# Four bias-and-relu steps of a loop divided between VectorE and ScalarE, each pair with a PSUM bank and a semaphore of its own

## The chip, the cores and the metric

The kernel runs on one core of one Trainium2 chip. The metric is device time in microseconds (us) of one execution; the time quoted is the median of several executions. A profiled execution gives the trace that is read below. Engines are named as the profile names them: PE is TensorE (PEld its weight loads, PEldq or PEq its sequencer), DVE is VectorE, ACT is ScalarE (ACTq its sequencer), POOL is GpSimd and SP is SyncE.

## The reference, cut to what matters

A block of windowed and latent attention over x of shape (4, 512, 128), a layer norm, and then a mixture of experts with a layer norm. The change lies in the second part:

```python
h = jnp.mod(x_flat[:, :2].sum(axis=1).astype(jnp.int32), 8)
sel = jnp.stack([h, jnp.mod(h + 1, 8)], axis=1)          # two neighbouring experts of each row
...
y = jnp.maximum(x_flat @ W1e + b1e, 0.0) @ W2e + b2e     # 128 -> 512 -> 128, for each expert
out += (any(sel == e) / 2) * y
x = layernorm(x + out)
```

## The kernel before, in words

The attention works through 16 tiles of 128 rows (until about 135 us of the trace). Each finished row is scattered by its first expert into a table `groups` in DRAM, so that rows of one expert lie together. The second part then works on tiles of 128 rows that all have the same pair of experts e and e + 1. The first five tiles (FULL = 5) are written out one by one. The next eleven are the turns of one loop, `Fori(FULL, last)`, which stands once in each engine's program and is kept together by semaphores alone. What is left of each expert (up to 40 rows) comes behind the loop, in "slots".

Each engine works through its own program in order. A turn of the loop, as TensorE does it (L1633 to L1649; all matmuls are fp32, and each shows as two weight loads and two matmuls):

- `up` with w1a: four chunks c = 0 to 3 of expert e's hidden layer into bank bA, then semaphore `up_a`. It waits for the transposed rows `xsT` (`xT_out`) and for `w1a_ok`.
- `up` with w1b: four chunks for expert e + 1 into bank bB, then `up_b`.
- down, first half (L1642): four chunks of `ha` into bank bL, each behind its own count of `relu`.
- `columns`: the transpose of the next tile's rows (L1503), then `xT_up`.
- down, back half (L1648): four chunks of `hb`, each behind its own count of `relu_b`; then `down`, and the branch back to the loop's head (L1632).

ScalarE (L862 to L881) waits for `up_a`, does four relus bA to `ha` (L867), reads the next expert's number from a table into a register (L371), and then makes four copies in SBUF that bring the next tile's weights into place: `w1a` (L872), `w1b` behind `up_b` (L875), `w2a` behind `half_down` (L878), `w2b` behind `down` (L881).

VectorE (L1230 to L1249) waits for `up_b`, does four relus bB to `hb` (L1236), copies `xsT` for the next turn (L1207), and then finishes the layer norm of the tile before: `yo` (L1201) may be written only when the store of the one before has landed. Behind that come `xb` (L1244), `y` (L1249), the moments (L1189, L1192) and the loop's branch. GpSimd stores `yo` with an indirect DMA (L654).

Banks: bA, bB and bX lie in the tensors that the profile calls bS; bT is a bank of its own, used in the attention, for one of the three tail transposes ahead of the loop (L1628, copied out by ScalarE at L852, semaphore `tail_out`) and for a sum behind the loop. It is idle within the loop.

Of the kernel before, what the change touches and what calls it, by code (L numbers as in the profile page):

```python
# [6 lines left out]
ACT = mybir.ActivationFunctionType  # L7
# [6 lines left out]
P = 128  # L14
# [4 lines left out]
def bass_windowed_latent_attention_hash_moe(  # L19
# [13 lines left out]
    FC = F // P  # L33
# [11 lines left out]
    FULL = (EARLY * P - E * (P - 1) + P - 1) // P  # L45
# [4 lines left out]
    TT = -(-E // GT)  # L50
# [6 lines left out]
    with ExitStack() as ctx:  # L57
        def sb(name, shape, dt=F32):
            return ctx.enter_context(nc.sbuf_tensor(name, shape, dt))

        def bank(name, dt=F32):
            return ctx.enter_context(nc.psum_tensor(name, [P, 512], dt))

        def sem(name):
            return ctx.enter_context(nc.semaphore(name))
# [13 lines left out]
        half = sb("half", [P, 2])  # L79
# [91 lines left out]
        w1a, w1b, w2a, w2b = (sb(n, [P, F]) for n in ("w1a", "w1b", "w2a", "w2b"))  # L171
# [3 lines left out]
        hb = sb("hb", [P, FC, P])  # L175
# [20 lines left out]
        bS = [ctx.enter_context(nc.psum_tensor(f"bS{j}", [P, 1024], F32)) for j in range(2)]  # L196
        own = [bS[j][:].rearrange("p (z c) -> p z c", c=256)[:, 0:4:3, :] for j in range(2)]
        bT = bank("bT")
        bV = bank("bV")
# [2 lines left out]
        rT, rM, aT, wO = (bL[:, i * P:(i + 1) * P] for i in range(4))  # L202


        bA, bB, bX, bY = bS[0][:, 0:512], bS[0][:, 512:1024], bS[1][:, 0:512], bV
        slot_sum = [bS[1][:, 512:1024], bV, bT]
        slot_turn = [bJ, bT, bS[1][:, 512:1024]]
        slot_back = [bJ, bL, bJ]
# [63 lines left out]
        tail_out = sem("tail_out")  # L272
# [26 lines left out]
        up_b = sem("up_b")  # L299
        relu = sem("relu")  # L300
        relu_b = sem("relu_b")
        down = sem("down")
        f_out = sem("f_out")
        biased = sem("biased")
# [52 lines left out]
        def load_bound(eng):  # L357
            return load_table(eng, bound_table, [0], table_ok, LAST, FULL + 1)[0]
# [5 lines left out]
        def first_expert(eng, name):  # L364
            kept_expert = eng.alloc_register(name)
            eng.reg_mov(kept_expert, load_table(eng, table[:, 0, :], [1], table_ok, E - 1)[0])
            return kept_expert
# [337 lines left out]
        def _(act):  # L705
# [153 lines left out]
            last = load_bound(act)  # L859
            act.wait_ge(f_in, 32 * (E + 1))  # L860
            kept_expert = first_expert(act, "act_expert")
            with act.Fori(FULL, last) as k:  # L862
                e = act.snap(kept_expert, min_val=0, max_val=E - 1)
                act.wait_ge(up_a, k + 1)
                act.wait_ge(full_ok, 1)
                for c in range(FC):
                    nc.scalar.activation(ha[:, c, :], bA[:, c * P:(c + 1) * P], ACT.Relu,  # L867
                                         bias=bias_of(e)(c)).then_inc(relu, 1)
                after = load_next(act, k)
                act.reg_mov(kept_expert, after)  # L870
                act.wait_ge(full_ok, 1)
                nc.scalar.copy(w1a[:], w1v[:, bass.ds(after * F, F)]).then_inc(w1a_ok, 1)  # L872
                act.wait_ge(up_b, k + 1)
                act.wait_ge(full_ok, 1)
                nc.scalar.copy(w1b[:], w1v[:, bass.ds(after * F + F, F)]).then_inc(w1b_ok, 1)  # L875
                act.wait_ge(half_down, k + 1)
                act.wait_ge(full_ok, 1)
                nc.scalar.copy(w2a[:], w2v[:, bass.ds(after * F, F)]).then_inc(w2a_ok, 1)  # L878
                act.wait_ge(down, k + 1)
                act.wait_ge(full_ok, 1)  # L880
                nc.scalar.copy(w2b[:], w2v[:, bass.ds(after * F + F, F)]).then_inc(w2b_ok, 1)  # L881

            for i, e in enumerate(ORDER):
# [4 lines left out]
                for c in range(FC):  # L888
                    nc.scalar.activation(h[:, c, 0:2 * TS], src[:, c * 2 * TS:(c + 1) * 2 * TS], ACT.Relu,
                                         bias=bias_at(e)(c)).then_inc(slot_relu, 1)  # L890

        @block.vector
        def _(dve):
# [18 lines left out]
            for c in range(2):  # L912
                h = slice(64 * c, 64 * c + 64)
                last = nc.vector.memset(Vx[h, :, :, :, 2 * HD + c:2 * HD + c + 1], 1.0)
# [227 lines left out]
            for t in range(T + 3):  # L1142
                b, k = divmod(t, KT_)
# [79 lines left out]
                finish(finished)  # L1223
                finished += 1

            dve.sem_inc(relu_b, FULL * FC)
            dve.sem_inc(xb_ok, FULL)
            last1 = load_table(dve, bound_table, [1], table_ok, LAST - 1, FULL)[0]
            kept_expert = first_expert(dve, "dve_expert")
            with dve.Fori(HEAD, last1) as last:  # L1230
                k = last + 1
                e = dve.snap(kept_expert, min_val=0, max_val=E - 1)
                dve.wait_ge(up_b, k + 1)
                dve.wait_ge(down, k)
                for c in range(FC):
                    nc.vector.tensor_scalar(hb[:, c, :], bB[:, c * P:(c + 1) * P],  # L1236
                                            b1c[:, bass.ds(e * FC + FC + c, 1)], 0.0, ALU.add, ALU.max).then_inc(relu_b, 1)
                column_copy(k + 1)
                dve.wait_ge(out_in, last * 16)
                dve.wait_ge(rs_ok, k)  # L1240
                finish(FULL - 1)
                dve.wait_ge(kept, k * 16 + 16)
                dve.wait_ge(y_ok, k)
                nc.vector.scalar_tensor_tensor(xb[:], b2f[:, bass.ds(e * D, D)], 0.5, xrow[:, bass.ds(k * XW, D)],  # L1244
                                               ALU.mult, ALU.add).then_inc(xb_ok, 1)
                dve.reg_mov(kept_expert, load_next(dve, k))
                dve.wait_ge(down, k + 1)
                dve.wait_ge(xb_ok, k + 1)
                nc.vector.scalar_tensor_tensor(y2[:, FULL - 1, :], bL[:, 0:D], 0.5, xb[:], ALU.mult,  # L1249
                                               ALU.add).then_inc(y_ok, 1)  # L1250
                moments(k, FULL - 1)
# [41 lines left out]
        def _(pe):  # L1293
# [208 lines left out]
                    pe.wait_ge(xT_out, k)  # L1502
                    nc.tensor.transpose(bX[:, 0:P], xs[:], ident[:]).then_inc(xT_up, 1)  # L1503

            def up(bank_of, k, w, done):
                pe.wait_ge(xT_out, k + 1)
                for c in range(FC):
                    last = mm(bank_of(c)[:, c * P:(c + 1) * P], w[:, c * P:(c + 1) * P], xsT[:], start=True, stop=True)  # L1508
                last.then_inc(done, 1)

# [96 lines left out]
            for j in range(FULL):  # L1607
# [14 lines left out]
                if j == FULL - 2:  # L1622
                    last = load_bound(pe)
# [5 lines left out]

            pe.wait_ge(summed, T)  # L1630
            pe.wait_ge(first_in, 64)
            with pe.Fori(FULL, last) as k:  # L1632
                pe.wait_ge(w1a_ok, k + 1)  # L1633
                up(lambda c: bA, k, w1a, up_a)
                pe.wait_ge(w1b_ok, k + 1)
                up(lambda c: bB, k, w1b, up_b)
                pe.wait_ge(y_ok, k)
                pe.wait_ge(w2a_ok, k + 1)
                by_act = k * FC + FULL * FC
                for c in range(FC):  # L1640
                    pe.wait_ge(relu, by_act + c + 1)
                    i = mm(bL[:, 0:D], ha[:, c, :], w2a[:, c * P:(c + 1) * P], start=(c == 0), stop=False)  # L1642
                i.then_inc(half_down, 1)
                columns(k + 1)
                pe.wait_ge(w2b_ok, k + 1)
                for c in range(FC):
                    pe.wait_ge(relu_b, k * FC + c + 1)
                    i = mm(bL[:, 0:D], hb[:, c, :], w2b[:, c * P:(c + 1) * P], start=False, stop=(c == FC - 1))  # L1648
                i.then_inc(down, 1)  # L1649

# [99 lines left out]
```

## Time and profile before

| what | value |
|---|---|
| median of 3 executions | 236.63 us (236.63 to 238.31) |
| the profiled execution | 237.75 us, of which the trace spans 235.8 us |
| mean granted clock of TensorE over the span | 0.964 of full |
| busy: PE, DVE, ACT | 88%, 61%, 59% of the span |
| the loop | from about 166 us to 212.7 us of the trace, 11 turns |

The span is the stretch between the first and the last instruction in the trace; the 1.95 us beside it lie around it and are not shown. A row of a trace timeline gives start and duration in us, the engine, the line, the operation with its output and inputs, and in brackets how long the engine had been idle before it and what ended that.

### The profile page before, as it was taken

Reading aid. Unit: us, or ns where it says so; the run is one execution under the profiler, and the core shown is the slowest. Engines: PE = TensorE matmul, PEld = TensorE weight load, DVE = VectorE, ACT = ScalarE, POOL = GpSimd, SP = SyncE. Lnnn points to the kernel's source line nnn. Section 1 sums busy time; section 2 is a strip of 40 time slices with the busy share of each in tenths; the row PEclk is TensorE's granted clock in tenths of the full one; section 3 lists DMA queues with packets and bytes.
Section 4 is the critical chain, followed back from the end, with each engine's and each line's share of the span. In section 5 each row is a group of like instructions: output and inputs, shape, how many; then the busy total and the mean of one; then the engine's idle time right before and its main releaser. Section 6 shows DMA issues by size and latency. Waiting matters only on the chain.

```text
span 235.8 us, 11051 instructions
## 1 busy us (share of the span) xinstructions
PE 206.6 (88%) x4113; PEld 169.6 (72%) x4113; DVE 144.4 (61%) x520; ACT 138.2 (59%) x383; POOL 112.3 (48%) x208
## 2 busy tenths in 40 slices
PE   7879999999998999969998959992999999999910
PEld 3446668867777667857777749992899999999900
DVE  7955438786867857748888824761365756662230
ACT  3535567765666647735667216671577878788600
POOL 6485034751744246761565640647245454455161
PEclk9979999999999999999999997999799999999995
DMA  3231120033312331233010174453121121210000
GB/s 100 59 92 49 49 96 3 4 93 92 90 19 83 92 102 28 78 103 105 16 39 16 44 227 145 160 164 108 27 57 45 45 56 45 56 33 15 14 10 13
DMA packets 19162, 15.76 MB, mean 67 GB/s; under 512 B 2526, under 2 KB 15752, under 8 KB 19120
## 3 DMA queue, kind: packets, MB, share of 16 engines
q1 hardware_dynamic: 17712, 12.79, 19.2%
q0 software_dynamic: 1120, 2.25, 3.0%
q8 instruction: 30, 0.49, 0.9%
q10 hardware_dynamic: 288, 0.13, 0.2%
q14 instruction: 12, 0.10, 0.1%
HBM read 12.38 MB, written 2.80 MB: 64 GB/s over the span
## 4 chain that ended last, share of the span: by engine, by line
PE 69%; issue 8%; DVE 6%; SPq 5%; DMA 4%; ACT 3%; POOL 1%; DVEq 1%; POOLq 0%; ACTq 0%
PE bS L1508 9%; PE bT L1451 8%; PE bS L1394 4%; PE bV L1466 4%; PE bS L1419 4%; PE bL L1648 4%; PE bJ L1370 3%; PE bL L1642 3%; PE bS L1433 2%; PE bL L1558 2%; SPq L353 2%; PE bV L1474 2%; PE bS L1401 2%; PE bS L1666 2%; PE bJ L1327 2%
## 5 line engine op out<-in xcount | busy, mean ns | idle before, releaser
L778 ACT COPY PTs<-bT 128x512 f32<-128x512 f32 (+3 forms) x48 | 25.9, 539 | 18.1 <-PE bT L1451 18.0
L1451 PE MATMUL bT<-ident,Pr 128*128 128x128 f32 x168 | 27.1, 277 | 0.3 <-issue 0.3
L587 POOL TENSOR_SCALAR rstd<-mv 128x1 f32<-128x1 f32 x16 | 3.8, 237 | 42.8 <-DVE mv L1010 42.8
L1451 PEld LDWEIGHTS bT<-ident,Pr 128*128 128x128 f32 x168 | 19.5, 141 | 5.4 <-issue 4.2
L603 POOL DMA_INDIRECT groups<-x,pos x16 | 16.6, 1040 | 13.9 <-DVE pos L1060 10.6
L765 ACT ACTIVATE Pr<-bS 128x512 f32<-128x512 f32 x32 | 20.1, 629 | 3.0 <-PE bS L1433 2.9
L965 DVE TENSOR_REDUCE mx<-bS 128x8 bf16<-128x512 f32 x32 | 21.4, 677 | 0.0
L654 POOL DMA_INDIRECT out<-yo,idx x12 | 12.6, 1050 | 14.0 <-DVE yo L1201 12.2
L970 DVE TENSOR_REDUCE mx<-bS 128x8 bf16<-128x128 f32 (+3 forms) x16 | 7.8, 491 | 18.4 <-issue 13.0
L1236 DVE TENSOR_SCALAR hb<-bS,b1c 128x128 f32<-128x128 f32 x44 | 12.4, 343 | 9.4 <-PE bS L1508 7.3
L741 ACT COPY Vx<-bJ 64x256 f32<-64x256 f32 x32 | 12.0, 374 | 9.1 <-PE bJ L1370 8.9
L867 ACT ACTIVATE ha<-bS,b1c 128x128 f32<-128x128 f32 x44 | 12.5, 368 | 7.5 <-PE bS L1508 7.5
L1466 PE MATMUL bV<-Vx,PTs 128*32 128x18 f32 x1024 | 15.2, 186 | 0.5 <-issue 0.3
L1466 PEld LDWEIGHTS bV<-Vx,PTs 128*32 128x32 f32 x1024 | 12.4, 111 | 3.6 <-issue 3.4
L1370 PE MATMUL bJ<-wvg,xT 128*32 128x64 f32 (+1 forms) x512 | 12.2, 228 | 2.7 <-issue 2.4
L1508 PE MATMUL bS<-xsT,w1a 128*128 128x128 f32 x88 | 13.1, 295 | 0.8
L593 POOL TENSOR_SCALAR x<-y,mv,rstd 128x128 f32<-128x128 f32 x15 | 12.7, 845 | 1.7
L1508 PEld LDWEIGHTS bS<-xsT,w1a 128*128 128x128 f32 x88 | 11.4, 203 | 2.4 <-issue 2.4
L1508 PE MATMUL bS<-xsT,w1f 128*128 128x128 f32 x80 | 12.0, 302 | 0.8 <-issue 0.8
L1648 PE MATMUL bL<-w2b,hb 128*128 128x128 f32 x88 | 12.1, 280 | 0.6 <-DVE hb L1236 0.6
L379 POOL TENSOR_TENSOR Kx<-KT,slot 128x512 f32<-128x512 f32 x12 | 12.4, 1038 | 0.0
L1419 PE MATMUL bS<-GKx,GQT 128*128 128x256 f32 (+1 forms) x48 | 11.7, 352 | 0.7 <-POOL GKx L572 0.7
(305 smaller groups left out, 557.4 us busy)
## 6 DMA issues: line engine op xcount, KB each, us to landing
w_s<-in_L_ffn_W SPq DMA_DIRECT2D x18, 256.0 KB
w1f<-in_L_ffn_W SPq DMA_DIRECT2D x10, 256.0 KB, 2.7
xrow<-groups SPq DMA_DIRECT2D x16, 64.5 KB, 2.0
x_tok<-in_L_attn_x SPq DMA_DIRECT2D x4, 256.0 KB, 3.5
xs<-groups SPq DMA_DIRECT2D x12, 64.0 KB
groups<-padrows SPq DMA_DIRECT2D x1, 516.0 KB, 5.3
b2r<-in_L_ffn_b SPq DMA_DIRECT2D x1, 512.0 KB, 3.6
groups<-x,pos POOLq DMA_INDIRECT x16, 2.8
```

Of the source, the lines that this page charges most:

```text
L593: nc.gpsimd.tensor_scalar(x1[:, t, 0:D], y[:, q, :], mv[:, q, 0:1], rstd[:, q, :], ALU.subtract, ALU.mult).then_inc(ln_done, 1)
L603: nc.gpsimd.indirect_dma_start(seg, bass.IndirectOffsetOnAxis(ap=pos[:, t:t + 1], axis=0), x1[:, t, :], None).then_inc(done, 16)
L654: nc.gpsimd.indirect_dma_start(rows_out, bass.IndirectOffsetOnAxis(ap=idx[:], axis=0), yo[:, FULL - 1, :], None, bounds_check=T * P - 1, o ...
L765: nc.scalar.activation(Pr[:, t % 2, j, :].rearrange("p (z c) -> p z c", z=2), own[j], ACT.Exp, scale=SCALE).then_inc(exped[j], 1)
L778: nc.scalar.copy(PTs[:, j, 0:m, :], bT[:, 0:m * P].rearrange("p (c q) -> p c q", c=m)).then_inc(turned_out, 1)
L965: nc.vector.tensor_reduce(mx[:, j, :].rearrange("p (z h) -> p z h", z=2), own[j].rearrange("p z (h k) -> p z h k", h=4), AX.X, ALU.max).th ...
L1370: last = mm(bJ[r * W:(r + 1) * W, at:at + wide], xT[:, b % 2, w:w + W], wvg[:, c, 0:wide], start=True, stop=True)
L1419: last = mm(bS[0][:, 256 + m * P:256 + (m + n) * P], GQT[:, b % 2, k * P:(k + 1) * P], GKx[:, b % 2, m:m + n, :, :].rearrange("p m h l -> ...
L1451: last = nc.tensor.transpose(bT[:, c * P:(c + 1) * P], Pr[:, t % 2, j, c * P:(c + 1) * P], ident[:])
L1466: last = mm(bV[i * W:(i + 1) * W, a * PW:(a + 1) * PW], PTs[:, j, c, i * W:(i + 1) * W], Vx[:, q, i, a, :], start=True, stop=True)
L1508: last = mm(bank_of(c)[:, c * P:(c + 1) * P], w[:, c * P:(c + 1) * P], xsT[:], start=True, stop=True)
L1648: i = mm(bL[:, 0:D], hb[:, c, :], w2b[:, c * P:(c + 1) * P], start=False, stop=(c == FC - 1))
```

## The change

The back half's relus are divided. TensorE writes chunks 0 and 1 of the second `up` into bB as before and posts a new semaphore `up_b_half` behind them; chunks 2 and 3 go into bank bT (`bB2`), and `up_b` comes behind the last one. VectorE waits for `up_b_half` and does chunks 0 and 1 only. ScalarE does chunks 2 and 3, with `relu_back` as semaphore, between its copies of `w1a` and `w1b`. TensorE's last two down chunks wait for `relu_back`. Since bT holds a tail transpose ahead of the loop, TensorE waits for all three tail copies (`tail_out`) before it enters the loop.

```diff
-        bA, bB, bX, bY = bS[0][:, 0:512], bS[0][:, 512:1024], bS[1][:, 0:512], bV
+        bA, bB, bX, bY, bB2 = bS[0][:, 0:512], bS[0][:, 512:1024], bS[1][:, 0:512], bV, bT
...
+            act.sem_inc(relu_back, FULL * FC // 2)
+            act.sem_inc(up_b_half, FULL)
             with act.Fori(FULL, last) as k:
...
                 nc.scalar.copy(w1a[:], w1v[:, bass.ds(after * F, F)]).then_inc(w1a_ok, 1)
                 act.wait_ge(up_b, k + 1)
                 act.wait_ge(full_ok, 1)
+                for c in range(FC // 2, FC):
+                    nc.scalar.activation(hb[:, c, :], bB2[:, c * P:(c + 1) * P], ACT.Relu,
+                                         bias=bias_of(e + 1)(c)).then_inc(relu_back, 1)
                 nc.scalar.copy(w1b[:], w1v[:, bass.ds(after * F + F, F)]).then_inc(w1b_ok, 1)
...
-                dve.wait_ge(up_b, k + 1)
+                dve.wait_ge(up_b_half, k + 1)
                 dve.wait_ge(down, k)
-                for c in range(FC):
+                for c in range(FC // 2):
                     nc.vector.tensor_scalar(hb[:, c, :], bB[:, c * P:(c + 1) * P],
...
-            def up(bank_of, k, w, done):
+            def up(bank_of, k, w, done, half=None):
                 pe.wait_ge(xT_out, k + 1)
                 for c in range(FC):
+                    if c == FC // 2 and half is not None:
+                        last.then_inc(half, 1)
...
             pe.wait_ge(first_in, 64)
+            pe.wait_ge(tail_out, TT)
             with pe.Fori(FULL, last) as k:
...
-                up(lambda c: bB, k, w1b, up_b)
+                up(lambda c: bB2 if c >= FC // 2 else bB, k, w1b, up_b, up_b_half)
...
-                    pe.wait_ge(relu_b, k * FC + c + 1)
+                    if c < FC // 2:
+                        pe.wait_ge(relu_b, k * (FC // 2) + c + 1)
+                    else:
+                        pe.wait_ge(relu_back, by_back + c - FC // 2 + 1)
```

Where the new steps stand on ScalarE, before, from the last front relu to the end of the turn (a row is one instruction; ISA and REGISTER_ALU are register steps of the sequencer, in brackets the semaphores waited for):

```order
L867 ACTIVATE ha<-bS,b1c 128x128
L371 ISA
L371 TENSOR_LOAD table
L371 ISA x2
L872 ISA [waits full_ok]
L872 COPY w1a<-w_s 128x512
L875 ISA [waits full_ok,up_b]
L875 COPY w1b<-w_s 128x512
L878 REGISTER_ALU [waits full_ok,half_down]
L878 COPY w2a<-w_s 128x512
```

The same stretch of ScalarE in the changed kernel (its lines are numbered a few higher):

```order
L871 ACTIVATE ha<-bS,b1c 128x128
L373 ISA
L373 TENSOR_LOAD table
L373 ISA x2
L876 ISA [waits full_ok]
L876 COPY w1a<-w_s 128x512
L880 ISA [waits full_ok,up_b]
L880 ACTIVATE hb<-bT,b1c 128x128
L880 ISA
L882 ISA
L882 COPY w1b<-w_s 128x512
L885 REGISTER_ALU [waits full_ok,half_down]
```

Two relus have come in behind the copy of `w1a`; `w1b` and all that follows it stand two relus later.

The end of a turn on TensorE before, from the next tile's transpose to the branch:

```order
L1503 MATMUL bS<-ident,xs 128x128 [waits xT_out,tile_in]
L1647 REGISTER_ALU [waits w2b_ok]
L1648 MATMUL bL<-w2b,hb 128x128 [waits relu_b]
...
L1632 REGISTER_ALU
L1632 COMPARE_AND_BRANCH
```

And in the changed kernel:

```order
L1510 MATMUL bS<-ident,xs 128x128 [waits xT_out,tile_in]
L1659 ISA [waits w2b_ok]
L1662 MATMUL bL<-w2b,hb 128x128 [waits relu_b]
L1659 REGISTER_ALU
L1662 MATMUL bL<-w2b,hb 128x128 [waits relu_back] x2
L1642 REGISTER_ALU
L1642 COMPARE_AND_BRANCH
```

The last two chunks now wait for ScalarE's count, and two register steps between chunks are gone. Ahead of the loop, its entering branch reads `[waits first_in,summed]` before and `[waits tail_out,first_in,summed]` now.

## Rows read from the trace of the kernel before

**Rows 1.** The page, part 1: busy time of each engine.

```profile
PE 206.6 (88%) x4113; PEld 169.6 (72%) x4113; DVE 144.4 (61%) x520; ACT 138.2 (59%) x383; POOL 112.3 (48%) x208
```

**Rows 2.** Chain of waits, turn's end (start us, us, what).

```profile
191.71 0.89 PE bL L1648 x8
192.60 0.07 issue
192.67 2.02 PE bS L1508 x16
```

**Rows 3.** Windows: busy us by engine, granted PE clock, DMA share, GB/s.

```profile
180.58:212.70 32.12, 31.58 (x265) 30.36 (x265) 20.31 (x81) 27.17 (x64) 16.02 (x32) 1.00 0.16 46
```

**Rows 4.** Timeline of PEld, one steady turn; last row from a narrow window.

```profile
188.62 0.97 PEld L1508 LDWEIGHTS bS<-xsT,w1a 128*128 128x128 f32 x8 [0.23 <-issue]
...
191.44 0.97 PEld L1648 LDWEIGHTS bL<-w2b,hb 128*128 128x128 f32 x8
192.64 0.97 PEld L1508 LDWEIGHTS bS<-xsT,w1a 128*128 128x128 f32 x8 [0.23 <-issue]
...
192.11 0.30 PEld L1648 LDWEIGHTS bL<-w2b,hb 128*128 128x128 f32 x2
```

**Rows 5.** Timeline of DVE in the same turn.

```profile
190.93 1.12 DVE L1236 TENSOR_SCALAR hb<-bS,b1c 128x128 f32<-128x128 f32 x4 [0.86 <-PE bS L1508]
191.98 0.28 DVE L1207 COPY xsT<-bS 128x128 f32<-128x128 f32 x1
```

**Rows 6.** Line L1632, PE's sequencer, 192.05 to 192.7 us: ns min/median/max, start.

```profile
L1632 PEldq COMPARE_BRANCH  x1: 207/207/207, 192.2 to 192.2; - x1
L1632 PEldq FUSED_REGOPS  x1: 41/41/41, 192.5 to 192.5; - x1
```

**Rows 7.** Timeline of ACT in the same turn.

```profile
189.92 1.14 ACT L867 ACTIVATE ha<-bS,b1c 128x128 f32<-128x128 f32 x4 [0.61 <-PE bS L1508]
191.06 0.62 ACT L872 COPY w1a<-w_s 128x512 f32 x1
191.58 0.61 ACT L875 COPY w1b<-w_s 128x512 f32 x1
...
192.71 0.62 ACT L881 COPY w2b<-w_s 128x512 f32 x1
```

**Rows 8.** Timeline of ACT ahead of the loop: a copy, then two relus.

```profile
164.08 0.27 ACT L795 COPY xsT<-bS 128x128 f32<-128x128 f32 x1 [4.61 <-PE bS L1503]
164.24 0.63 ACT L790 ACTIVATE hb<-bS,b1c 128x128 f32<-128x128 f32 x2
```

**Rows 9.** Timeline, DVE and PEld in the loop's first and third turn.

```profile
170.31 1.13 DVE L1236 TENSOR_SCALAR hb<-bS,b1c 128x128 f32<-128x128 f32 x4 [1.67 <-issue]
170.71 1.07 PEld L1648 LDWEIGHTS bL<-w2b,hb 128*128 128x128 f32 x8 [0.79 <-DVE hb L1236]
...
172.06 0.97 PEld L1508 LDWEIGHTS bS<-xsT,w1a 128*128 128x128 f32 x8 [0.28 <-issue]
...
178.86 1.13 DVE L1236 TENSOR_SCALAR hb<-bS,b1c 128x128 f32<-128x128 f32 x4 [0.44 <-issue]
179.27 1.07 PEld L1648 LDWEIGHTS bL<-w2b,hb 128*128 128x128 f32 x8 [0.31 <-DVE hb L1236]
180.58 0.52 PEld L1508 LDWEIGHTS bS<-xsT,w1a 128*128 128x128 f32 x4 [0.24 <-issue]
```

**Rows 10.** Chain of waits, the store ahead of the third turn.

```profile
173.02 3.21 DMA out<-yo,idx
```

**Rows 11.** Windows around the loop's entry, as rows 3.

```profile
160.95:164.36 3.41, 0.64 (x5) 0.63 (x5) 0.00 (x0) 0.28 (x2) 2.78 (x4) 1.00 0.25 68
164.36:167.77 3.41, 3.22 (x16) 3.02 (x15) 0.56 (x2) 1.27 (x6) 0.00 (x0) 0.50 0.21 58
```

**Rows 12.** Timeline at the loop's entry, PEld and ACT.

```profile
166.17 1.75 PEld L1508 LDWEIGHTS bS<-xsT,w1a 128*128 128x128 f32 x8
166.57 0.23 ACT L852 COPY xTt<-bS 128x80 f32<-128x80 f32 x1
```

More of the change, by code:

```diff
@@ L301, in bass_windowed_latent_attention_hash_moe @@
         relu_b = sem("relu_b")
+        relu_back = sem("relu_back")
+        up_b_half = sem("up_b_half")
         down = sem("down")
@@ L1224, in _ @@
                 finished += 1
-            dve.sem_inc(relu_b, FULL * FC)
+            dve.sem_inc(relu_b, FULL * FC // 2)
             dve.sem_inc(xb_ok, FULL)
@@ L1639, in _ @@
                 by_act = k * FC + FULL * FC
+                by_back = k * (FC // 2)
                 for c in range(FC):
```

## The prediction

> **What bounds the kernel now.** The page comes first: PE is busy 88% of the span and DVE and ACT near 60% [rows 1], so an edit that takes work from VectorE is worth only what TensorE waits for VectorE. The chain of waits shows where. Through the loop it runs on PE alone; at the end of each turn stand the back half of the down matmuls, a short "issue" and the next turn's first matmuls [rows 2]. From 180.58 to 212.70 there are 8 turns in 32.12 us, 4.02 us each, with PE busy 31.58 us at full clock [rows 3]. Read so, TensorE is the bound and the relus cost nothing.
>
> The weight loads tell it more exactly. From 188.62 to 191.44 the 25 loads of both ups, the front half and the transpose start, 0.11 us each, and from 191.44 the back half goes on at that pitch; its last chunk (the last two loads) starts at 192.11. But the next turn starts at 192.64, after 0.23 us of idle, not at 192.11 + 2 x 0.11 = 192.33 [rows 4]. In that gap PE's sequencer runs the branch: 207 ns from 192.2 and a register step at 192.5 [rows 6]. It reaches the branch only when it has let the last chunk go, and that chunk waits for VectorE's fourth relu, which ends at 190.93 + 1.12 = 192.05 [rows 5], 0.06 before the chunk. So there is a ring: second `up` ends, four relus (1.12), 0.06, the last chunk, 0.53 from there to the next turn (192.11 to 192.64), and on to the second `up`. A later last relu lengthens each turn by as much; an earlier one would put the branch under running matmuls. The whole forecast is when the last relu ends now.
>
> **The steady turns.** VectorE's pair would end about 0.5 us earlier than its fourth relu did, and starts earlier still. That is worth nothing as long as ScalarE's pair ends later. ScalarE begins the front relus at 189.92, ends them at 191.06, starts the copy of `w1a` at once and `w1b` at 191.58 [rows 7]. The new pair takes the place of `w1b`, so it starts at 191.58 (`up_b` is past by then, since VectorE had already started at 190.93 on it). Its length is that of a pair behind a copy elsewhere in this kernel, 0.63 us; the copy there of 0.27 us was followed after 0.16, so operations of ScalarE overlap by about 0.1 from copy to relu as from copy to copy [rows 8]. End: 191.58 + 0.63 = 192.21. With the same 0.06 and 0.53 the next turn starts at 192.21 + 0.06 + 0.53 = 192.80 instead of 192.64: 0.16 us later. The ring then runs through ScalarE (first `up`, front relus, `w1a`, the pair, last chunk, branch), each turn starts where the one before put it, and nothing gives the 0.16 back. 8 turns x 0.16 = **+1.3 us**.
>
> The rest of ScalarE's queue fits: `w1b`, `w2a` and `w2b` move behind the pair by 0.52 or so; `w2b` would start near 193.2, end near 193.8, and the next front relus are due at 189.92 + 4.18 = 194.10. TensorE needs `w1b` 8 loads into the next turn, at 193.7, and gets it at 192.7. VectorE's copy of `xsT` may come forward from 191.98; it was not what the turn waited for.
>
> The Trainium skill (ScalarE: Activation LUTs, "What ACT_TABLE_LOAD costs") gives an ACTIVATE with a per-partition bias 280 ns and 0.833 ns an element, and an overlap of about 93 ns; by that a pair of 128 elements is 0.68 us, not the row's 0.63, and the 8 turns would cost 0.4 us more. The row is of this very operation, so it stands.
>
> **The first three turns.** In turns one and three VectorE is late for other reasons, and TensorE waited for its first relu 0.79 and 0.31 us [rows 9]. In the third turn that lateness comes from the stores: `yo` waits for the landing of the last store, 3.21 us [rows 10], and the change doesn't touch it. The first relu stays at 178.86, the first chunk at 179.27. But the second relu ends at 178.86 + 0.26 + 0.34 = 179.46 (0.26 is a relu's pitch, (1.13 - 0.34) / 3, with 0.34 for one), the second chunk starts at 179.52, and 6 more loads at 0.11 follow: 180.19. ScalarE's pair, in step with its own late start, lets the last chunk go near 179.65, so the branch ends about 180.18, under the matmuls. The fourth turn then starts at 180.19, not 180.58 [rows 9]: **-0.39 us**. The same happens in the first turn (171.8 for 172.06), but the third turn's wait swallows it.
>
> **The loop's entry.** TensorE now waits for the last tail copy, which ends at 166.57 + 0.23 = 166.80, and only then takes the branch that had run under the tail transposes: with 0.06 and 0.53 as above it starts at about 167.4 instead of 166.17 [rows 12]. Part of that is given back because the granted clock is 0.50 there, until 167.77 [rows 11], and the first eight loads take 1.75 us [rows 12] where they take 0.97 later [rows 4]: the front half is done some 0.6 us later. That is less than the 0.79 us for which TensorE then waited for VectorE's first relu, at 170.31, which hangs on VectorE's own register loads [rows 9]. I cost it at nothing; its cover is those 0.79 us and, behind them, the 0.31 us of the third turn. Uncovered it would be 0.6. One semaphore more on TensorE and two register steps fewer are bounded by 0 and 2 x 0.03 us a turn, and I take 0.
>
> **Sum.** +1.3 - 0.4 = +0.9 us. The profiled execution took 237.75 us, of which 1.95 lie around the span, and would take 238.6; the median of the runs is 1.1 us lower than that execution, 236.63, and the shift is the same, so **237.5 us**. A difference under 1%, 2.4 us, is about what a measurement of this kernel cannot tell from no change; so the forecast is no change that is told apart, on the slow side.
>
> **Rivals.**
> *The pair is off the ring.* TensorE's loads run without a break through the back half, so the turn may be TensorE's own 4.02 us with a branch that always costs 0.3. Then only the third turn's gain stays: 236.63 - 0.39 = 236.2. Against it: the last chunk starts 0.06 after the fourth relu ends, just as the first does in turns one and three where the wait is plain (170.31 + 0.34 = 170.65 to 170.71). 12%.
> *Faster.* Were ScalarE's pair done by about 191.8, the branch would run under the matmuls and a turn start at 192.33 instead of 192.64: 8 x -0.31 - 0.4 = -2.9, 233.7 us. It needs the pair 0.4 us earlier than the copy of `w1a` lets it go. 5%.
> *Slower, ScalarE without overlap.* At 191.06 the copy of `w1a` starts exactly when the last front relu ends [rows 7], no overlap. The sequencer's table load stands between these two, which explains it. If it is the change of operation instead, the pair starts when `w1a` ends, 191.06 + 0.62 = 191.68, and if its two relus, with a bias address each, don't overlap either, it takes 2 x 0.37: end 192.42, 0.21 later again. A turn is 0.37 longer than before: 8 x 0.37 - 0.4 = +2.6, 239.2 us. It is decided at 0.35 a turn, where the sum passes 1%. Against it are rows 8. 11%.
> *Slower, the clock.* TensorE did 0.64 us of work in the 3.41 us before 164.36, and its clock fell to 1.2 GHz until 167.77 [rows 11]. The change takes about 1 us of work out of that slow stretch. If the clock then stays low for as long again, to 171.2, the front half ends about 1.2 us later than with a rise on time, the third turn's stores start some 0.7 us later because `yo` stands behind the copy of `xsT`, and all that follows does: +0.9 + 0.7, 238.2 us. The Trainium skill (TensorE: Matmul & The Clock Gate, "What's actually happening") says that the clock is throttled by default and that activity releases it, which speaks for this rival, since the edit takes activity away there; the trace agrees as far as it goes, the clock fell after the idle stretch and rose after the busy one. Against it, most of the work ahead of the rise stays. 8%.
>
> **How the numbers follow.** The forecast as summed, 62%: its own bounds are 0.10 to 0.22 a turn (0.06 either way for how the pair sits on the copy), 237.0 to 238.0. Off the ring 12%, faster 5%, no overlap 11%, the clock 8%, and 2% for anything else. Chances: faster by over 1% 0.05; slower by over 1% 0.11, of which the no-overlap rival holds nearly all; within 1% 0.84. The range 236.0 to 239.2 takes in all but the fast rival and half of the slow one, with the spread of the runs (236.63 to 238.31 before) on top.
>
> **What would show it.** In the profile after: turns of about 4.18 us in the steady stretch; ScalarE's pair starting 0.52 after the copy of `w1a`, and PE idle at the back half, put down to ACT; VectorE's `hb` group at half its count with idle in front of it larger; the fourth turn starting about 0.4 us sooner after the first relu of the third; TensorE entering the loop near 167.4 with the first relu of VectorE still at 170.31; and everything up to 166 us as before. Turns of 4.02 or less would say that the ring is not where I put it; turns of 4.38, that ScalarE doesn't overlap. The forecast is wrong as a whole if ScalarE reaches its pair at another time than the end of `w1a` less 0.1.

## The result, and the profile after

The changed kernel takes 240.31 us (median of 10 executions, 237.76 to 242.43); the kernel before, timed beside it, 236.63 us (10 executions, 235.18 to 240.7). The ratio is 1.0124 with a 95% interval of 1.0074 to 1.0175, so the change costs 2.9 us of 236.63. The forecast was 237.5 us in a range up to 239.2; 236.63 x 1.0124 = 239.6 lies above that range too. (The ratio leaves disturbed executions out, which is why it is below that of the two medians.)

The profiled execution took 239.98 us with a span of 238.0 us, against 235.8 before. What lies ahead of the loop differs by more than half a microsecond from trace to trace, so both traces are counted here from one event, the load for the transpose of the loop's first rows, to the start of the fourth turn, and from there to the first matmul behind the loop. First the windows of the kernel before (columns as in rows 3):

```profile
163.71:180.58 16.87, 15.82 (x111) 14.61 (x111) 8.45 (x32) 11.17 (x30) 6.28 (x13) 0.90 0.16 44
180.58:212.63 32.05, 31.51 (x264) 30.30 (x264) 20.24 (x81) 27.10 (x64) 16.02 (x32) 1.00 0.16 46
```

The same two stretches of the changed kernel:

```profile
163.00:181.30 18.30, 17.43 (x111) 16.56 (x111) 7.32 (x26) 12.32 (x36) 6.04 (x13) 0.75 0.14 40
181.30:214.85 33.55, 32.96 (x264) 31.20 (x264) 17.50 (x64) 30.52 (x81) 16.07 (x32) 1.00 0.16 45
```

Together they are 51.85 us for 48.92, 2.93 more, about as much as the measured difference: 1.43 us up to the fourth turn, 1.50 us in the eight turns behind it. (The spans differ by only 2.2 us, since the stretch ahead of the first of these loads was 0.71 us shorter in the changed kernel's trace, 163.00 for 163.71.) These are two single executions, and below it shows that such an agreement with the medians is partly chance. The mean granted clock of the first stretch fell from 0.90 to 0.75.

One steady turn, which answers to rows 4, 5 and 7. Weight loads of the changed kernel (the last row from a narrow window):

```profile
189.64 0.97 PEld L1517 LDWEIGHTS bS<-xsT,w1a 128*128 128x128 f32 x8 [0.24 <-issue]
...
192.46 1.11 PEld L1662 LDWEIGHTS bL<-w2b,hb 128*128 128x128 f32 x8
193.81 0.97 PEld L1517 LDWEIGHTS bS<-xsT,w1a 128*128 128x128 f32 x8 [0.23 <-issue]
...
193.27 0.30 PEld L1662 LDWEIGHTS bL<-w2b,hb 128*128 128x128 f32 x2
```

ScalarE and VectorE in that turn:

```profile
190.94 1.14 ACT L871 ACTIVATE ha<-bS,b1c 128x128 f32<-128x128 f32 x4 [0.34 <-PE bS L1517]
192.08 0.62 ACT L876 COPY w1a<-w_s 128x512 f32 x1
192.60 0.62 ACT L880 ACTIVATE hb<-bT,b1c 128x128 f32<-128x128 f32 x2
193.12 0.61 ACT L882 COPY w1b<-w_s 128x512 f32 x1
...
191.50 0.61 DVE L1243 TENSOR_SCALAR hb<-bS,b1c 128x128 f32<-128x128 f32 x2 [0.56 <-PE bS L1517]
192.77 0.29 DVE L1214 COPY xsT<-bS 128x128 f32<-128x128 f32 x1 [0.65 <-PE bS L1510]
```

VectorE is through with its pair at 192.11, more than a microsecond ahead of ScalarE. ScalarE's pair starts 0.52 us behind the start of the copy of `w1a` and ends at 193.22; the last chunk goes 0.05 later, at 193.27, and the next turn 0.54 after that. The back half's loads take 1.11 us where they took 0.97, and the turn is 4.17 us long. The groups of the changed kernel over the eight turns name the wait, small as it looks:

```profile
L1662 PE MATMUL bL<-w2b,hb 128*128 128x128 f32 x64 | 9.9, 292 | 0.0
...
L1662 PEld LDWEIGHTS bL<-w2b,hb 128*128 128x128 f32 x64 | 8.6, 189 | 0.5 <-ACT hb L880 0.2
```

The loop's entry answers to rows 12 and 9. Weight loads of the changed kernel:

```profile
163.00 0.18 PEld L1510 LDWEIGHTS bS<-ident,xs 128*128 128x128 f32 x1 [4.53 <-DMA xs<-groups]
...
165.40 0.23 PEld L1637 LDWEIGHTS bS<-ident,xt 80*128 80x128 f32 x1
166.64 1.78 PEld L1517 LDWEIGHTS bS<-xsT,w1a 128*128 128x128 f32 x8 [1.01 <-issue]
...
170.01 1.83 PEld L1653 LDWEIGHTS bL<-w2a,ha 128*128 128x128 f32 x8
171.72 0.23 PEld L1510 LDWEIGHTS bS<-ident,xs 128*128 128x128 f32 x1
171.93 1.08 PEld L1662 LDWEIGHTS bL<-w2b,hb 128*128 128x128 f32 x8
172.93 0.97 PEld L1517 LDWEIGHTS bS<-xsT,w1a 128*128 128x128 f32 x8
```

Its last tail copy on ScalarE, and VectorE's first relus of the loop:

```profile
166.00 0.23 ACT L854 COPY xTt<-bS 128x80 f32<-128x80 f32 x1
...
169.88 0.61 DVE L1243 TENSOR_SCALAR hb<-bS,b1c 128x128 f32<-128x128 f32 x2 [1.80 <-PE bS L1517]
```

The front down matmuls of the same turn in the kernel before:

```profile
168.79 1.07 PEld L1642 LDWEIGHTS bL<-w2a,ha 128*128 128x128 f32 x8
```

Between the last tail transpose and the first turn TensorE is idle for 1.01 us. The weight loads of the front down matmuls then take 1.83 us, where the kernel before had 1.07 in this turn. A window over that stretch shows the clock at 0.50 throughout:

```profile
161.91:172.15 10.24, 8.41 (x38) 7.99 (x39) 1.91 (x7) 4.38 (x15) 2.97 (x5) 0.50 0.15 41
```

Before, the low stretch ended at 167.77 after 3.41 us [rows 11]. Here it lasts 10.24, and it began earlier, 1.1 us ahead of the first rows' load at 163.00, where before it began 0.7 us behind it. VectorE's first relus of the loop came at 169.88, two microseconds ahead of TensorE's need at 171.93: TensorE no longer waited for VectorE but was late itself.

### The profile page after: what moved, and what is told of

Read it like the earlier page. It is cut to its first block, busy times and chain, and to the rows that moved or that the text cites. A ratio compares the mean times of both kernels' runs of the same rounds, so it can differ in the third digit from the quotient of the medians.

```text
span 238.0 us, 11030 instructions
## 1 busy us (share of the span) xinstructions
PE 207.7 (87%) x4113; PEld 170.9 (72%) x4113; DVE 142.2 (60%) x498; ACT 143.3 (60%) x405; POOL 112.7 (47%) x208
## 4 chain that ended last, share of the span: by engine, by line
PE 71%; SPq 9%; issue 8%; DVE 5%; ACT 3%; POOL 1%; DMA 1%; ACTq 0%; POOLq 0%; DVEq 0%
PE bS L1517 8%; PE bT L1458 8%; PE bL L1662 5%; PE bL L1653 5%; PE bV L1473 4%; PE bS L1401 4%; SPq L355 4%; PE bS L1426 4%; PE bJ L1377 3%; PE bS L1440 3%; PE bL L1567 2%; PE bT L1517 2%; PE bS L1408 2%; PE bV L1481 2%; PE bS L1680 2%
## 5 line engine op out<-in xcount | busy, mean ns | idle before, releaser
L1458 PE MATMUL bT<-ident,Pr 128*128 128x128 f32 x168 | 27.6, 281 | 0.3 <-issue 0.2
L1662 PE MATMUL bL<-w2b,hb 128*128 128x128 f32 x88 | 13.4, 291 | 0.0
L1653 PE MATMUL bL<-w2a,ha 128*128 128x128 f32 x88 | 12.8, 292 | 0.0
L802 ACT COPY attT<-bL 128x128 f32<-128x128 f32 x16 | 4.3, 266 | 14.1 <-PE bL L1558 14.1
```

What stands on the lines that cost most here:

```text
L1458: last = nc.tensor.transpose(bT[:, c * P:(c + 1) * P], Pr[:, t % 2, j, c * P:(c + 1) * P], ident[:])
```

## The experiments

All times are of the whole kernel, each against the kernel before on the same chip. The trace of each is read as above.

**The entry wait alone.** The kernel before, with this:

```diff
             pe.wait_ge(first_in, 64)
+            pe.wait_ge(tail_out, TT)
             with pe.Fori(FULL, last) as k:
```

> The kernel before, with one line of the change alone: TensorE waits for the three tail copies before it enters the loop. Turns stay at 4.02 us in every theory. Theory A (the entry wait costs through the clock): the gap of about 1 us that stood ahead of the loop in the changed kernel's profile appears here too, TensorE's granted clock stays at 0.50 for more than one stretch of 3.4 us around the entry in at least some executions, the fourth turn starts 1 to 2 us later counted from the last tail copy, and the time is 1 to 3 us above the kernel before. Theory B (my prediction: the wait is covered by VectorE's lateness in the first turn): the fourth turn starts no later, and the time is within 0.3 us of the kernel before.

Only 6 executions were had (median 238.62 us; before 236.21), too few for an interval. In the trace the eight turns took 32.05 us as before, the stretch up to the fourth turn 17.35 for 16.87, and the low clock lasted 6.83 us instead of 3.41. It was run again:

> The kernel before with the entry wait alone once more, for an interval, since the first time gave too few comparable executions. By the first run's trace, where the fourth turn started 0.5 us later and a second low stretch of the clock showed: 0.5 to 1.5 us above the kernel before, mean clock about 0.01 lower. By the covered-wait theory: no difference in either.

Median 239.01 us against 237.42, ratio 1.0083 (1.005 to 1.0116): 2.0 us for one wait. The windows of this run:

```profile
162.85:181.13 18.28, 17.42 (x111) 16.62 (x112) 8.57 (x32) 11.27 (x30) 5.95 (x12) 0.75 0.15 39
181.13:213.31 32.18, 31.57 (x265) 30.34 (x265) 20.27 (x81) 27.14 (x65) 16.02 (x32) 1.00 0.18 47
```

And its weight loads at the entry:

```profile
166.49 1.78 PEld L1508 LDWEIGHTS bS<-xsT,w1a 128*128 128x128 f32 x8 [1.01 <-issue]
...
169.86 1.83 PEld L1643 LDWEIGHTS bL<-w2a,ha 128*128 128x128 f32 x8
```

It has the changed kernel's picture up to the fourth turn, with none of the rest of the change: the same gap of 1.01, the same 1.78 and 1.83, clock 0.75, 18.28 us for 18.30. The covered-wait theory, mine, is out: the wait alone costs time. How much of it the clock takes is less sure than one trace makes it look. In the first run's trace the fourth turn came 0.5 us later, in the second's 1.4, and the low clock had begun 0.2 us behind the first rows in the one and 1.1 us ahead of them in the other (table below), which is no part of the edit.

Of the executions without a trace only the time and the mean clock over the whole span were kept, and that mean doesn't settle it. I had expected it about 0.01 lower; its median is 0.96 here and in the kernel before beside it. It mixes the entry with low stretches elsewhere: the trace of the kernel before has two more of 3.41 us ahead of the loop, from 14.17 and from 140.47 us, and the trace of this run has none between 10 us and the loop's first rows but the one that reaches into the loop.

**The changed kernel without it.** The wait stands inside the loop, where it is long past:

```diff
-            pe.wait_ge(tail_out, TT)
             with pe.Fori(FULL, last) as k:
...
                 pe.wait_ge(w1b_ok, k + 1)
+                pe.wait_ge(tail_out, TT)
                 up(lambda c: bB2 if c >= FC // 2 else bB, k, w1b, up_b, up_b_half)
```

> The changed kernel with the wait for the tail copies moved into the loop, ahead of the second up, where it is long past; nothing else is changed. Theory A (entry wait and clock): no idle at the entry, the clock is back at full as in the kernel before in most executions, the third turn's gain of 0.3 to 0.4 us shows, turns stay at 4.17 us: about 0.9 us above the kernel before, so 2 us or more below the changed kernel. Theory B (the time comes from the turns alone or from something else of the change): no more than 0.5 us below the changed kernel.

Median 238.54 us against 236.21, ratio 1.0105 (1.0064 to 1.0147), while the changed kernel has 1.0124 (1.0074 to 1.0175). The intervals overlap, so the times alone don't show what the move brought; the expected 2 us didn't show in them. By the time this kernel is 2.5 us above the kernel before, at least 1.5 by its interval, where my forecast without any cost at the entry was 0.9. The profiled execution was the fastest of the twelve (235.77 us), so its trace can't speak for that median. What it shows of the two stretches:

```profile
160.55:177.02 16.47, 16.37 (x111) 15.59 (x112) 7.05 (x26) 12.18 (x36) 6.04 (x13) 0.82 0.16 43
177.02:210.56 33.54, 32.98 (x265) 31.18 (x265) 17.66 (x65) 30.49 (x81) 16.03 (x32) 1.00 0.16 45
```

The eight turns are as in the changed kernel (33.54 for 33.55). The first stretch is 1.83 us shorter than there and 0.40 shorter than before. That looks like the gain at the third turn which I had forecast at 0.39, but it is a sum of four differences: 0.14 more up to the loop (2.60 for 2.46 us), then turns of 5.51, 4.18 and 4.18 us for 5.89, 4.05 and 4.47. The third turn itself gained 0.29. Low clock lasted 6.83 us, though, not 3.41 as I had expected. It had begun 0.8 us before the first rows came, where in the kernel before it began 0.7 us after.

**The gap filled.** The changed kernel, with work that nobody reads in the gap:

```diff
+            for _ in range(5):
+                mm(bL[:, 0:256], spare[:, 0:P], spare[:, 0:256], start=True, stop=True)
             pe.wait_ge(tail_out, TT)
             with pe.Fori(FULL, last) as k:
```

> The changed kernel with five idle-filling bf16 matmuls (128x256, their output is never read) on TensorE ahead of the wait for the tail copies, so that TensorE is busy in the 1 us gap at the loop's entry; the wait and the branch behind it stay. Theory A (the gap costs through the clock): the clock comes back to full after one low stretch as in the kernel before, the mean clock rises by 0.01 or so, the fourth turn starts 1 us or more sooner counted from the last tail copy, 1 to 2 us below the changed kernel. Theory C (the gap costs by its own length, through the order of the waits in the first turns): the time stays within 0.5 us of the changed kernel.

The unaltered changed kernel ran beside it:

> The changed kernel unaltered, so that the filled one of this call has it beside it on the same chip. Every theory: 2 to 4 us above the kernel before, mean granted clock about 0.95 where the kernel before has 0.96 or more.

Unaltered: 240.21 us against 238.12, ratio 1.021 (1.0083 to 1.0336); its trace repeats the first one, 18.43 and 33.56 us, clock 0.74 in the first of these stretches. The mean over its span is 0.962, not the 0.95 that I had expected. Filled: 239.39 us, ratio 1.0151 (1.0002 to 1.03). The time can't tell these two apart. Windows and entry of the filled one:

```profile
162.97:179.88 16.91, 16.01 (x116) 14.53 (x117) 6.83 (x25) 12.25 (x36) 6.03 (x13) 0.90 0.15 41
```

```profile
165.42 0.93 PEld L1642 LDWEIGHTS bL<-spare 128*128 128x128 bf16 x5
166.41 1.23 PEld L1517 LDWEIGHTS bS<-xsT,w1a 128*128 128x128 f32 x8
...
168.45 1.01 PEld L1655 LDWEIGHTS bL<-w2a,ha 128*128 128x128 f32 x8
169.38 0.14 PEld L1510 LDWEIGHTS bS<-ident,xs 128*128 128x128 f32 x1
169.97 1.00 PEld L1664 LDWEIGHTS bL<-w2b,hb 128*128 128x128 f32 x8 [0.44 <-DVE hb L1243]
```

The wait is still there and the loop is entered as late after the tail transposes (166.41, 1.19 us behind the last one's load at 165.22; 1.24 in the changed kernel). But the clock was low for one stretch of 3.41 us, the front down matmuls took 1.01 us, and the wait for VectorE is back, 0.44 us of the cover that I had counted on. The stretch is 1.4 us shorter than the changed kernel's. The same late entry therefore cost little where the clock was up soon, which speaks for the clock and against the gap's own length. The 1.4 us aren't the fillers' alone, though: here the low clock began 0.5 us behind the first rows, in the changed kernel 1.1 us ahead of them. Nearest to it in that is the first run of the entry wait alone, with the gap unfilled and the low clock from +0.2 us, where it lasted 6.83 us. The eight turns behind took 33.81 us in the filled kernel, 0.26 more than in the changed one.

**The idle time ahead of the loop filled.** The kernel before, with fillers where TensorE waits for the loop's first rows:

```diff
                 else:
+                    for _ in range(30):
+                        mm(bL[:, 0:256], spare[:, 0:P], spare[:, 0:256], start=True, stop=True)
                     columns(FULL)
```

> The kernel before with 30 idle-filling bf16 matmuls (128x256, output never read) on TensorE in the 4.3 us in which it waits for the loop's first rows, just ahead of the loop. If TensorE's clock falls because of that idle time, the low stretch at 164 us is gone, and what stands behind it on TensorE (tail transposes, front of the first turn) is shorter by about 1.5 us; but the first turn waits for VectorE at 170.31 and the third for the stores, so I expect no more than 0.5 us off the time. If the first turns are bounded by TensorE after all, 1 us or more.

238.24 us against 238.12, ratio 1.0047 (0.9973 to 1.0121): no difference. In the trace the low stretch is gone and the fourth turn comes 0.98 us sooner, which is more than I expected and isn't found again in the time. Windows of this run, from its first rows to the fourth turn:

```profile
165.10:180.99 15.89, 14.25 (x111) 13.13 (x112) 8.46 (x32) 11.10 (x30) 6.39 (x13) 1.00 0.17 45
```

Almost half of the 0.98 lies in the third turn, which took 4.04 us for 4.47. Here `yo` waited for no store and the back half for no relu:

```profile
176.66 0.35 DVE L1201 TENSOR_SCALAR yo<-y,mv,rstd 128x128 f32<-128x128 f32 x1
...
179.79 0.97 PEld L1650 LDWEIGHTS bL<-w2b,hb 128*128 128x128 f32 x8
```

The two runs with the entry wait alone have third turns of 4.03 and 4.08 us. All three have VectorE's four relus as in the kernel before, so the 0.31 us of rows 9, on which the forecast gain rests, belong to the execution that was profiled and not to every one.

**ScalarE's pair first.** The wait inside, and the pair ahead of the copy of `w1a`:

```diff
                                          bias=bias_of(e)(c)).then_inc(relu, 1)
+                act.wait_ge(up_b, k + 1)
+                for c in range(FC // 2, FC):
+                    nc.scalar.activation(hb[:, c, :], bB2[:, c * P:(c + 1) * P], ACT.Relu,
+                                         bias=bias_of(e + 1)(c)).then_inc(relu_back, 1)
                 after = load_next(act, k)
...
-                act.wait_ge(up_b, k + 1)
...
-                for c in range(FC // 2, FC):
-                    nc.scalar.activation(hb[:, c, :], bB2[:, c * P:(c + 1) * P], ACT.Relu,
-                                         bias=bias_of(e + 1)(c)).then_inc(relu_back, 1)
```

> As the run with the wait inside the loop, but ScalarE does its two back relus ahead of the copy of w1a instead of behind it. If the last relu and the branch behind it are on the ring, the pair ends about 0.5 us earlier, the branch runs under the matmuls, and turns fall from 4.17 to 3.7 to 3.8 us (ScalarE's own work of a turn, about 3.75, may then set them): 2 to 3 us below the kernel before. If the turn is TensorE's own 4.02 with a branch that always costs 0.3, turns are 4.02 and the time is within 0.5 us of the kernel before.

234.21 us against 236.21, ratio 0.9914 (0.9878 to 0.995): 2.0 us below the kernel before. The windows:

```profile
164.26:180.37 16.11, 15.49 (x110) 14.37 (x111) 6.81 (x25) 11.78 (x35) 5.95 (x13) 0.89 0.16 44
180.37:211.16 30.79, 30.79 (x267) 30.57 (x265) 17.79 (x66) 29.89 (x81) 16.12 (x33) 1.00 0.18 49
```

The eight turns take 30.79 us for 33.54 with the pair behind the copy and 32.05 before; a steady one takes 3.81. The idle time before the first `up` is gone: PE is busy all of the second window. (This execution took 236.28 us, more than the median, but the same edit with fillers, below, has 30.79 us again.) ScalarE too has hardly any idle time left in a turn:

```profile
200.93 1.13 ACT L871 ACTIVATE ha<-bS,b1c 128x128 f32<-128x128 f32 x4
201.94 0.64 ACT L875 ACTIVATE hb<-bT,b1c 128x128 f32<-128x128 f32 x2
202.66 0.62 ACT L880 COPY w1a<-w_s 128x512 f32 x1
```

**The banks without the sharing.** Two banks, two semaphores, all four relus on VectorE, the wait inside:

```diff
-                dve.wait_ge(up_b, k + 1)
+                dve.wait_ge(up_b_half, k + 1)
...
                 for c in range(FC):
+                    if c == FC // 2:
+                        dve.wait_ge(up_b, k + 1)
-                    nc.vector.tensor_scalar(hb[:, c, :], bB[:, c * P:(c + 1) * P],
+                    nc.vector.tensor_scalar(hb[:, c, :], (bB if c < FC // 2 else bB2)[:, c * P:(c + 1) * P],
```

> The bank split without the sharing: the back half is written to two banks with a semaphore each, and VectorE does all four relus, starting at the half; ScalarE is as in the kernel before, the wait for the tail copies is inside the loop. If the ring runs through the fourth relu, that relu ends about 0.45 us earlier, the branch is hidden and turns are 3.7 to 3.8 us: 2 to 3 us below the kernel before. If the ring isn't there: 4.02 us turns, within 0.5 us of the kernel before.

235.88 us against 236.21, ratio 1.0016 (0.9974 to 1.0058): no difference in time, where I had expected 2 to 3 us. Its trace:

```profile
163.42:180.22 16.80, 16.04 (x111) 14.76 (x112) 8.45 (x32) 11.19 (x30) 6.10 (x13) 0.90 0.16 43
180.22:210.72 30.50, 30.47 (x265) 30.07 (x265) 21.01 (x81) 27.14 (x64) 16.05 (x32) 1.00 0.18 49
```

The eight turns are 1.55 us shorter than before (3.71 to 3.74 and 3.89 to 3.90 us in turn), so the ring did run through VectorE's fourth relu, and an earlier start of the relus gives back the branch. That this isn't in the time is open; one trace is one execution.

**Three and one.** As with the pair first, but chunks 0 to 2 for VectorE in bB and chunk 3 for ScalarE in bT:

```diff
+    BK = 3
...
-                for c in range(FC // 2, FC):
+                for c in range(BK, FC):
...
-                for c in range(FC // 2):
+                for c in range(BK):
...
-                        pe.wait_ge(relu_back, by_back + c - FC // 2 + 1)
+                        pe.wait_ge(relu_back, by_back + c - BK + 1)
```

> As the run with ScalarE's pair ahead of the copy of w1a, but divided three and one: chunks 0 to 2 in bank bB for VectorE, chunk 3 in bank bT for ScalarE, ahead of w1a. With the pair ahead ScalarE had no idle left in its 3.81 us turns, and with all four on VectorE the turns went 3.71 and 3.90 in turn. If each of those two engines was the bound, taking 0.26 us off ScalarE lets turns fall to TensorE's 3.71: 0.8 us less over 8 turns. If something else sets 3.81, the turns stay.

236.58 us against 237.42, ratio 0.9948 (0.9912 to 0.9984). The eight turns took 30.60 us, steady ones still 3.79 to 3.82. So it wasn't ScalarE's pair that kept turns at 3.81, and what does stays open. ScalarE now waits 0.31 to 0.36 us ahead of `w1a`, where its sequencer loads the next expert's number, and what it gave away in relus it idles there:

```profile
195.21 0.38 ACT L876 ACTIVATE hb<-bT,b1c 128x128 f32<-128x128 f32 x1
195.90 0.62 ACT L881 COPY w1a<-w_s 128x512 f32 x1 [0.31 <-issue]
```

**The best two with the idle time filled.** The pair first, and three and one, each with the 30 fillers:

> ScalarE's pair ahead of the copy of w1a and the wait inside the loop (as in the run with the pair first), with the 30 idle-filling matmuls in the wait for the loop's first rows. Turns 3.81 us. If the low clock at the entry costs anything, below the run with the pair first, so 2.5 to 4 us below the kernel before; if not, as that run, 2 us below the kernel before.

236.57 us (6 executions) against 238.12, ratio 0.9855 (0.9451 to 1.0258): it settles nothing. Its trace has 15.77 and 30.79 us.

> The three and one division with the 30 idle-filling matmuls (128x256, output never read) in TensorE's wait for the loop's first rows. Turns as in the run without them; with the clock kept up at the entry the fourth turn starts about 0.3 us sooner counted from the first of those rows' transpose: 3 us below the kernel before. If the fillers hold up the first rows, no gain over the run without them.

234.73 us against 237.42, ratio 0.9884 (0.9821 to 0.9948), 2.8 us below the kernel before. The trace has 15.78 and 30.64 us at full clock, for 16.60 and 30.60 without the fillers. The intervals of this one, of three and one without fillers (0.9912 to 0.9984) and of the pair first (0.9878 to 0.995) overlap, so which is the best stays open; that all three beat both kernels is shown.

The clock at the entry, from all the traces. Each had the long wait for the rows ahead of it:

| kernel | gap at the entry | low clock began, from the first rows' load | it lasted | first rows' load to fourth turn |
|---|---|---|---|---|
| before | no | +0.7 us | 3.41 us | 16.87 us |
| pair first | no | +0.4 | 3.41 | 16.11 |
| banks alone | no | +0.3 | 3.41 | 16.80 |
| wait inside | no | -0.8 | 6.83 | 16.47 |
| three and one | no | -1.1 | 6.83 | 16.60 |
| entry wait, first run | 1.01 us | +0.2 | 6.83 | 17.35 |
| entry wait, second run | 1.01 | -1.1 | 10.24 | 18.28 |
| changed kernel | 1.01 | -1.1 | 10.24 | 18.30 |
| changed kernel again | 1.01 | -0.8 | 10.24 | 18.43 |
| gap filled | filled | +0.5 | 3.41 | 16.91 |

Against a trace without a gap that began about alike, each of the four with a gap has 3.41 us more of low clock (6.83 for 3.41 from +0.2, 10.24 for 6.83 from between -0.8 and -1.1). When it began is no doing of the edits at the entry; between the trace of the kernel before and that of the changed kernel it moved by 1.7 us, so by this table one of the two further 3.41 us there goes with the earlier start and one with the gap.

## Why the prediction was wrong

The forecast was +0.9 us, and +2.9 came out. The step that failed is **the loop's entry**, "I cost it at nothing; its cover is those 0.79 us". The wait made the gap I had worked out: TensorE entered 0.41 us after the last tail copy (0.6 forecast) with 1.01 us idle. But I took the clock of the trace before for it. In all four traces with the gap the low clock went on for 3.41 us more than in the traces without one that began about alike, and the front half of the first turn ran at half clock, so that TensorE came 2 us after the start of VectorE's first relu instead of before it. The cover was gone. Against the run with the wait inside, the entry costs 1.83 us in the trace; alone, on the kernel before, it costs 0.5 and 1.4 in its two traces (17.35 and 18.28 for 16.87) and 2.0 in time (1.2 to 2.8 by the interval). That the wait costs is shown by the time; that it costs through the clock rests on single traces. The mechanism stood among my rivals as "the clock", at 8% and priced at 0.7 us on top of the forecast. Its chance was too small because I counted on the same rise at 167.77, and its price too small because it had the rise only 3.41 us late, at 171.2, and took for granted that the low stretch would begin where it did in the trace before. The Trainium skill (TensorE: Matmul & The Clock Gate, "What's actually happening") has TensorE throttled by default and released by activity. The traces agree as far as they go: with the gap the clock stayed low for 6.83 or 10.24 us, with fillers in the gap for 3.41, and with fillers in the idle time ahead of the loop it didn't fall there at all (1.00 from 165.10 to 180.99).

**The ring and the pair** held to 0.01 us: pair 0.52 behind `w1a`, 0.62 long, 0.05 to the last chunk, 0.54 to the next turn, turns of 4.17 for 4.18. The runs with the pair first and with the banks alone show the ring from the other side, since an earlier last relu took 1.3 and 1.55 us off the eight turns. The rivals "off the ring" and "ScalarE without overlap" are out: ScalarE's pair does overlap the copy by 0.1.

**The eight turns** were mis-sized by a little: +1.50 for +1.3. The forecast 0.16 a turn was 0.15 in turns four to seven. Turns eight to ten took 4.20, 4.22 and 4.27, and the eleventh, which ends the loop, 4.18 for 3.90 before. From the ninth turn on ScalarE's load of the next expert's number took longer, 329 and 380 ns, in the eleventh turn 404 ns:

```profile
L373 ACTq TENSOR_LOAD <-table x1: 404/404/404, 212.4 to 212.4; - x1
```

It took 276 ns at 191.4, and before it took 273 to 281 ns in all eleven turns. The load stands ahead of `w1a`, which started 0.05, 0.10 and 0.13 us behind the last front relu in these three turns and at once in the turns at 191 and 199 us; and the change had put ScalarE on the ring, so this delay counts. Why the load grew, and the 0.03 of the eighth turn, where it took 274 ns, isn't known.

**The third turn's gain**, -0.39 in the sum, is the second step that failed, though a number near it came out. The third turn took 4.17 us in the changed kernel and 4.18 with the wait inside, for 4.47 before: 0.30 at most. And it rests on the 0.31 us for which TensorE waited there in one execution of the kernel before, behind a `yo` that waited 0.53 us for its store; with the same relus the turn took 4.03, 4.04 and 4.08 us in the three other traces of the kernel before with one edit each, where `yo` didn't wait, and there nothing was to be gained. (With the banks alone it took 4.37.) That the stretch with the wait inside is shorter by 0.40, against 0.39 forecast, is luck. Without this term the forecast would have been +1.3 us for a change without a cost at the entry, nearer to the +2.5 (1.5 to 3.5) that the run with the wait inside showed in time.

In sum 1.50 - 0.40 + 1.83 = 2.93 us, which is the difference of the two traces, 51.85 - 48.92. The times don't add up so well: the entry wait alone gave +2.0 and the change without it +2.5, 4.5 us together, for +2.9 measured. So the failing of the entry's "nothing" is shown, and its exact share of the 2.9 us is not.

## What to carry to other kernels

Where work is shared with a second engine, place it in that engine's queue by when its result is wanted: the same two relus cost 0.15 us a turn behind a copy that holds them up by 0.52 us, and ahead of it saved 0.2. An issue gap at a loop's head is not always fixed; look at which instruction let the sequencer reach the branch. And a new wait on TensorE near a stretch of low clock isn't priced by its length alone: ask what clock the work behind it will run at, and put the wait where it is long past. Last, a gain that comes from one late store or one wait in one trace is worth looking for in a second trace before it goes into a sum.

## What the runs showed of the hardware

- TensorE's granted clock was at half for 3.41, 6.83 or 10.24 us around one place of the program, by kernel and by when the low stretch began against the work; an idle gap of 1.01 us inside it went with 3.41 us more of it, in four traces.
- From the last chunk let go to the first load behind the loop's branch TensorE takes 0.53 us. When that chunk was let go early, the branch was hidden: with the pair first PE was busy all of 30.79 us.
- A register load from a table by ScalarE's sequencer took 273 to 281 ns in the kernel before and up to 404 ns in the changed one, in a loop where VectorE loads from the same table (302 to 314 ns before).
- The stretch ahead of the loop, which most of these kernels have in common, ended between 160.55 and 165.19 us in the traces. That is more than any edit here moved, and why several times above settle nothing where a stretch of the trace does.
